# Search lookups by one comparison per query block, own-row sums ahead of the scan, and another place for the carry scatter

**Trace summary.** How to read it: one execution, slowest core, us unless ns; L and a number is a source line. 1 busy time by engine, 2 the same in 40 slices (tenths; PEclk the granted TensorE clock), 3 DMA queues, 4 the chain that set the end, 5 groups by cost and what they waited for, 6 DMA issues and landing times.

```text
span 2951.1 us, 31463 instructions
## 1 busy us (share of the span) xinstructions
PE 1905.9 (65%) x8060; PEld 1409.4 (48%) x8060; DVE 1503.9 (51%) x4252; ACT 824.7 (28%) x2506; POOL 1859.6 (63%) x1820
## 2 busy tenths in 40 slices
PE   1589999999999999994777777777777300000000
PEld 1467777777777777772545445454554200000000
DVE  7997777777546433434333333333333333333387
ACT  0134555555323324321233333323233100000000
POOL 1775545554565247315777777777777777777783
PEclk8689999999768759665555555555555555555555
DMA  5180000000000000001111111111111111111421
GB/s 135 77 340 1 2 2 2 2 2 31 10 11 10 7 9 6 2 3 20 33 30 33 29 35 29 33 30 33 33 30 34 26 19 19 19 19 19 150 69 23
DMA packets 123487, 104.52 MB, mean 35 GB/s; under 512 B 72996, under 2 KB 111999, under 8 KB 118143
## 3 DMA queue, kind: packets, MB, share of 16 engines
q1 hardware_dynamic: 70047, 72.80, 7.6%
q0 software_dynamic: 46288, 16.47, 6.6%
q10 hardware_dynamic: 7056, 14.02, 1.4%
HBM read 41.52 MB, written 61.57 MB: 35 GB/s over the span
## 4 chain that ended last, share of the span: by engine, by line
PE 35%; POOL 26%; DVE 17%; issue 14%; DMA 7%; ACT 1%; POOLq 0%; DVEq 0%; ACTq 0%; SPq 0%
POOL gathered L684 20%; PE bank L1631 10%; DMA gathered<-node_rows,ix_st 6%; PE bank L1718 6%; POOL ends L694 4%; PE bank L1704 4%; PE bank L1685 3%; DVE keys_a L892 3%; DVE keys_b L892 3%; PE bank L1624 2%; POOL gathered L680 2%; PE bank L1663 1%; PE bank L1644 1%; PE bank L1746 1%; PE bank L1584 1%
## 5 line engine op out<-in xcount | busy, mean ns | idle before, releaser
L684 POOL DMA_INDIRECT gathered<-node_rows,ix_st x938 | 909.8, 970 | 300.3 <-issue 276.3
L729 ACT ACTIVATE ring<-bank,cols 128x16 f32<-128x16 f32 x1472 | 371.2, 273 | 676.8 <-PE bank L1631 649.5
L1631 PEld LDWEIGHTS bank<-ring,params 128*128 128x128 f32 x2940 | 499.3, 221 | 126.6 <-ACT ring L729 56.3
L1631 PE MATMUL bank<-ring,params 128*128 128x16 f32 x2940 | 468.2, 272 | 2.2 <-ACT ring L729 2.2
L1361 DVE TENSOR_TENSOR sc_e<-gathered,fil 128x32 f32<-128x32 f32 x134 | 29.2, 218 | 812.7 <-DMA gathered<-node_rows,ix_st 812.7
L650 POOL DMA_INDIRECT area<-keys,line x184 | 201.4, 1095 | 193.6 <-DVE line L1003 139.9
L1806 PE MATMUL bank<-XT,params 128*128 x368 | 217.4, 694 | 159.4 <-ACT area L804 159.4
L1718 PE MATMUL bank<-XT,wr 128*128 128x256 f32 x736 | 276.4, 478 | 33.0 <-DVE ring L1270 28.2
L1820 PE MATMUL bank<-ident,lane_mg 128*128 128x128 f32 x8 | 2.1, 441 | 429.7 <-DVE lane_mg L1404 429.7
L1811 PE MATMUL bank<-params,area 128*128 128x64 f32 x736 | 253.2, 448 | 29.5 <-ACT area L804 29.5
L616 POOL TENSOR_TENSOR ring<-ring 128x256 f32<-128x256 f32 x87 | 86.6, 995 | 278.7 <-DVE ring L1272 274.1
(11 more groups left out here) (382 smaller groups left out, 3417.5 us busy)
## 6 DMA issues: line engine op xcount, KB each, us to landing
states<-lane_src SPq DMA_DIRECT2D x24, 1024.0 KB, 25.3
gathered<-node_rows,ix_st POOLq DMA_INDIRECT x1072, 2.4
states<-dump SPq DMA_DIRECT2D x136, 96.0 KB
experts_out<-area ACTq DMA_DIRECT2D x47, 256.0 KB, 2.0
XT<-experts_out SPq DMA_DIRECT2D x3, 2944.0 KB, 10.4
starts<-lane_src SPq DMA_DIRECT2D x4, 1024.0 KB, 7.1
area<-keys,line POOLq DMA_INDIRECT x184, 2.3
area<-experts_out SPq DMA_DIRECT2D x1, 2944.0 KB, 23.9
```

The source lines that it names most:

```text
L684: pool.indirect_dma_start(G[:, k, u, :], None, table, bass.IndirectOffsetOnAxis(ap=ix_st[:, k, u:u + 1], axis=0))\
L729: act.activation(hs[l][:, c % 3, j * B:(j + 1) * B], bank[STEP_BANK[l][c % 2]][:, j * B:(j + 1) * B], ACT.Tanh, bias=cols[:, B_B + l:B_B + ...
L1631: mm(bank[STEP_BANK[l][c % 2]][:, j * B:(j + 1) * B], aw[:, l, :], before_, start=False, stop=True, skip_group_check=True)\
```

**Timings so far.**

| | us |
|---|---|
| median of the runs | 2953.68 (2939.33 to 2958.94) |
| profiled execution, own time | 2952.84 |
| its span | 2951.1 |
| mean granted clock of TensorE | 0.648 |
| main loop's last rows kept (ACT line 777) | ends at 1355.7 |
| gathers of the scan (GpSimd lines 680 and 684) | 1360.7 to 2746.2 |
| gathers of the ends (GpSimd line 694) | 2753.7 to 2906.0 |

**Task.**

```python
def _L0_attn_ref(x, ...):
    x = jnp.einsum('bsi,hi->bsh', x, in_W) + in_b
    for l in range(2):
        bx = jnp.einsum('bsh,gh->bsg', x, B_W[l]) + B_b[l]
        dx = jnp.einsum('bsh,gh->bsg', x, D_W[l]) + D_b[l]
        def step(h, bxt):
            h = jnp.tanh(h @ A_W[l].T + bxt)
            return (h, h)
        _, hs = jax.lax.scan(step, h0, jnp.swapaxes(bx, 0, 1))
        y = jnp.einsum('bsh,gh->bsg', jnp.swapaxes(hs, 0, 1), C_W[l]) + C_b[l] + dx
        x = _layernorm(x + y, ln_w[l], ln_b[l])
    return jnp.einsum('bsh,oh->bso', x, out_W) + out_b

def _L0_ffn_ref(x, ..., edge_index):          # M = 16*735 nodes, 262144 edges
    h = (x_flat @ W_gat).reshape(M, HEADS, NUM_EXPERTS)
    src = jnp.concatenate([edge_index[0], loops])
    dst = jnp.concatenate([edge_index[1], loops])
    e = jax.nn.leaky_relu(a_src[src] + a_dst[dst], negative_slope=0.2)
    e_max = jax.ops.segment_max(e, dst, num_segments=M)
    ee = jnp.exp(e - e_max[dst])
    denom = jax.ops.segment_sum(ee, dst, num_segments=M)
    alpha = ee / (denom[dst] + 1e-16)
    agg = jax.ops.segment_sum(h[src] * alpha[:, :, None], dst, num_segments=M) + b_gat
    scores = _layernorm(agg, ln_gamma, ln_beta).reshape(M, HEADS, NUM_EXPERTS).mean(1)
    topk_s, topk_i = jax.lax.top_k(scores, 2)
    w = jax.nn.softmax(topk_s, axis=-1)
    for ei in range(NUM_EXPERTS):
        g = jnp.where(topk_i == ei, w, 0.0).sum(-1)
        out = out + g[..., None] * (jax.nn.gelu(x @ W1[ei] + b1[ei]) @ W2[ei] + b2[ei])
    return out
```

**Modification.**

- The search marks with one comparison the nodes that lie behind a row's first key (`rows_behind`, two buffers in turn), where before it marked those between the row's first key and the next row's with two passes. So that the product still picks one row's samples, TensorE first multiplies the samples with a matrix of steps (`row_steps`): each row then holds its difference to the row before. The shift of the rows' first keys by a DMA is gone.
- The plan of slots: while the search runs, its passes on VectorE may stand in 8 of the 16 slots of an iteration (before 12), and TensorE's picks start in slots 0, 5, 6, 9, 11, 12 or 15 alone. Picks 4 to 7 now alternate with `post` 0 to 3; picks 6 and 7 came after the node numbers before.
- After the sort, every odd iteration has three more products on zeros in slot 8; before, iterations below 9 and every eighth had them.
- The nodes' own-row maxima, exponentials and sums (`es`, `base`) are computed on VectorE ahead of the scan rather than behind it, with a smaller buffer for one product in two halves.
- At the end the scatter of the carry stands behind four gathers of ends, before behind 23.

The scan's body is moved in the text, and not changed.

```diff
@@ -413,17 +413,18 @@
 
 
         QUOTA = [1, 1, 1, 1, 1, 1, 1, 0, 0, 1, 1, 1, 1, 0, 0, 1]
+        SEARCH_QUOTA = [1, 0, 0, 0, 0, 1, 1, 0, 0, 1, 1, 1, 1, 0, 0, 1]
+        SEARCH_SLOTS = (0, 5, 6, 9, 11, 12, 15)
         SETUP_STEPS = 12
         BUILD = 11
         PHASES = [("v", BUILD + 1 + 132 - SETUP_STEPS)]
         for m in range(1, 8):
             PHASES += [("v", 1), ("gap", 1), ("t", 4), ("v", 2 * m), ("gap", 1), ("t", 4), ("v", 22)]
-        PHASES += [("sorted", 0), ("l", 7), ("gap", 3), ("l", 1), ("v", 2)]
+        PHASES += [("sorted", 0), ("l", 4), ("s", 1), ("l", 5), ("v", 2)]
 
         def pick(ks):
             phases = []
             for k in ks:
-                phases += [("v", 3), ("gap", 1)]
                 for g in range(len(GROUPS)):
...
@@ -432,9 +433,11 @@
             return phases
 
         POST = [("v", 3), ("l", 1)]
-        PHASES += pick(range(4)) + [("v", 4)] + POST + pick((4,)) + POST + pick((5,)) + POST + [("gap", 6)] + POST
+        PHASES += pick(range(4)) + [("v", 4)]
+        for k in range(4, 8):
+            PHASES += POST + pick((k,))
         PHASES += [("l", 1), ("gap", 4), ("l", 12), ("s", 1), ("l", 8), ("v", 1)]
-        PHASES += pick((6, 7)) + [("gap", 64)] + 4 * POST + [("l", 1), ("gap", (LAST - FIRST) * STEPS), ("v", 1)]
+        PHASES += [("gap", 32)] + 4 * POST + [("l", 1), ("gap", (LAST - FIRST) * STEPS), ("v", 1)]
 
         def plan():
             slots = (LAST - FIRST + 1) * STEPS
...
@@ -446,8 +449,9 @@
                 while n:
                     if at >= slots - 1:
                         return vec, ten, act, sorted_in
+                    quota = QUOTA if sorted_in is None else SEARCH_QUOTA
                     if kind in "vl":
-                        room = 3 * QUOTA[at % STEPS] if at >= 8 * STEPS else 3
+                        room = 3 * quota[at % STEPS] if at >= 8 * STEPS else 3
                         if used < room:
                             vec[at] += 1
                             used, n = used + (3 if kind == "v" else 1), n - 1
@@ -455,6 +459,8 @@
                             at, used = at + 1, 0
                     else:
                         at, used = at + 1, 9 if kind != "gap" else 0
+                        while kind == "s" and at % STEPS not in SEARCH_SLOTS:
+                            at += 1
                         n -= 1
                         if kind == "t":
                             ten[at] += 1
...
@@ -511,8 +517,6 @@
             rows_out(16)
             sp.wait_ge(s_sorted, 1)
             sp.dma_start(keys_d.rearrange("(p n) o -> p (n o)", p=P), KEYS[SORTED][:, :]).then_inc(s_keys, 16)
-            sp.wait_ge(s_rowd, 1)
-            sp.dma_start(rowd[0:P - 1, 1:2], rowd[1:P, 0:1]).then_inc(s_rown, 16)
             rows_out(26)
 
             def shift(r):
...
@@ -604,6 +608,8 @@
             pool.wait_ge(s_total, 1)
             pool.iota(queries[:, :], [[8, PN], [1, P // B], [T, B]], base=0, channel_multiplier=0,
                       allow_small_or_imprecise_dtypes=True).then_inc(s_query, 1)
+            pool.affine_select(out=row_steps, in_=ident[:, :], compare_op=ALU.not_equal, fill=-1.0,
+                               base=1, pattern=[[-1, P]], channel_multiplier=1).then_inc(s_query, 1)
 
 
             roots_by = Steps(pool, s_pol)
...
@@ -689,20 +695,21 @@
                 pool.wait_ge(s_dst[k], rounds * 16 + 16)
             pool.reg_add(last_place, none, P * RL - 1)
 
-            def ends_of(p):
-                for b in range(p * PN, (p + 1) * PN):
+            def ends_of(p, first, end):
+                for b in range(p * PN + first, p * PN + end):
                     pool.indirect_dma_start(ends[:, b, :], None, states_d,
                                             bass.IndirectOffsetOnAxis(ap=place[:, 1, b:b + 1], axis=0),
                                             bounds_check=last_place, oob_is_err=False).then_inc(s_end[p], 16)
 
-            ends_of(0)
+            ends_of(0, 0, 4)
             pool.wait_ge(s_zca, 16)
             pool.wait_ge(s_lout, 1)
             pool.reg_add(last_slot, none, MP - 1)
             pool.indirect_dma_start(carry_d, bass.IndirectOffsetOnAxis(ap=first_u[:, 1:2], axis=0), lane_out[:, :], None,
                                     bounds_check=last_slot, oob_is_err=False).then_inc(s_csc, 16)
+            ends_of(0, 4, PN)
             for p in range(1, PIECES):
-                ends_of(p)
+                ends_of(p, 0, PN)
 
         @block.scalar
         def _(act):
...
@@ -786,6 +793,9 @@
                 act.activation(pex[:, k].rearrange("p a h c -> p (a h c)"), arg[:, k].rearrange("p a h c -> p (a h c)"),
                                ACT.Exp).then_inc(s_exp, 1)
 
+            act.wait_ge(s_barg, 1)
+            act.activation(es[:, :, :, :].rearrange("p k n h -> p (k n h)"), es[:, :, :, :].rearrange("p k n h -> p (k n h)"),
+                           ACT.Exp).then_inc(s_bexp, 1)
             act.wait_ge(s_nrm[3], NCH)
             act.wait_ge(s_lo, 2)
             act.activation(hid[:, 0, :], zeros[:, :], ACT.Copy).then_inc(s_hid, 1)
@@ -817,9 +827,6 @@
                 for k in range(2):
                     exps(i, k)
 
-            act.wait_ge(s_barg, 1)
-            act.activation(es[:, :, :, :].rearrange("p k n h -> p (k n h)"), es[:, :, :, :].rearrange("p k n h -> p (k n h)"),
-                           ACT.Exp).then_inc(s_bexp, 1)
             act.wait_ge(s_larg, 1)
             act.activation(lane_mg[:, 2, :], lane_mg[:, 2, :], ACT.Exp).then_inc(s_lexp, 1)
             for p in range(PIECES):
...
@@ -938,44 +945,41 @@
                 spread = final.bitcast(i32).rearrange("p (s w) -> p s w", w=WIN)[:, :, 0:1].rearrange("p s o -> p (s o)")
                 link(dve.tensor_scalar(smp_i[:, 0, :], spread, 14, 0x7FFF, ALU.logical_shift_right, ALU.bitwise_and))
                 yield
+                dve.wait_ge(s_query, 2)
+                did(dve.tensor_copy(smp_f, smp_i[:, 0, :]))
+                yield
+                me.last()
+                dve.tensor_scalar(rowd[:, :], smp_i[:, 0, 0:1], first_row[:, 0:1], None, ALU.add).then_inc(s_rowd, 1)
+                yield
+                dve.wait_ge(s_rowd, 1)
+                did(dve.tensor_scalar(row8[:, :], piece_off[:, :], -1.0, rowd[:, 0:1], ALU.mult, ALU.add))
+                yield
+                dve.wait_ge(s_diff, 1)
+                link(dve.tensor_copy(smp_i[:, 0, :], bank[7][:, 0:NS]))
+                yield
                 did(dve.tensor_scalar(smp_i[:, 1, :], smp_i[:, 0, :], 0x7F80, None, ALU.bitwise_and))
                 yield
-                did(dve.tensor_scalar(smp_i[:, 2, :], smp_i[:, 0, :], 0x7F, None, ALU.bitwise_and))
-                yield
-                did(dve.memset(rowd[:, 1:2], 1e6))
-                me.last()
-                dve.tensor_scalar(rowd[:, 0:1], smp_i[:, 0, 0:1], first_row[:, 0:1], None, ALU.add).then_inc(s_rowd, 1)
+                link(dve.tensor_scalar(smp_i[:, 2, :], smp_i[:, 0, :], 0x7F, None, ALU.bitwise_and))
                 yield
                 did(dve.tensor_scalar(smpH[:, 0:NS], smp_i[:, 1, :], 1.0, None, ALU.mult))
                 yield
                 did(dve.tensor_scalar(smpL[:, 0:NS], smp_i[:, 2, :], 1.0, None, ALU.mult))
                 yield
-                dve.wait_ge(s_rowd, 1)
-                did(dve.tensor_scalar(row8[:, 0, :], piece_off[:, :], -1.0, rowd[:, 0:1], ALU.mult, ALU.add))
-                yield
-                dve.wait_ge(s_rown, 16)
-                did(dve.tensor_scalar(row8[:, 1, :], piece_off[:, :], -1.0, rowd[:, 1:2], ALU.mult, ALU.add))
-                yield
-                me.last()
-                dve.wait_ge(s_query, 1)
-
-                def row_ends(k):
-                    did(dve.tensor_scalar(below[:, :], queries[:, :], row8[:, 1, k:k + 1], None, ALU.is_le))
+                me.last()
+
+                def rows_behind(k):
+
+                    if k >= 2:
+                        dve.wait_ge(s_sp, (k - 1) * len(GROUPS))
+                    dve.tensor_scalar(behind[k % 2], queries[:, :], row8[:, k:k + 1], None, ALU.is_gt)\
+                       .then_inc(s_oh, 1)
                     yield
                     yield
 
-                yield from row_ends(0)
+                yield from rows_behind(0)
 
                 def pick(k):
                     r, pc = k // 4, k % 4
-                    if k:
-                        dve.wait_ge(s_sp, k * len(GROUPS))
-                    me.last()
-                    dve.scalar_tensor_tensor(out=onehot[:, :], in0=queries[:, :], scalar=row8[:, 0, k:k + 1],
-                                             in1=below[:, :], op0=ALU.is_gt, op1=ALU.mult).then_inc(s_oh, 1)
-                    yield
-                    yield
-                    yield
                     for g, (b0, b1_) in enumerate(GROUPS):
                         n = b1_ - b0
                         got = bank[7][:, 0:n * (NS + 1)].rearrange("p (n s) -> p n s", s=NS + 1)
```

(134 more changed lines are left out.)

1 line of the change is left out of this document (removed).

**Outcome.** The kernel now needs 4.4% less time.

| | before | after |
|---|---|---|
| median of the runs, us | 2948.69 (2939.33 to 2958.94) | 2820.14 (2815.42 to 2822.64) |
| ratio, 95% interval | | 0.9561 (0.9523 to 0.9599) |
| span of the profiled execution, us | 2951.1 | 2817.2 |
| main loop's last rows kept (start), us | 1355.5 | 1227.1 |
| first gather of the scan, us | 1360.7 | 1232.0 |

The kernel became 4.4% faster. Of the 133.9 us between the two spans, 128.4 us are gone by the end of the main loop. From there to the first gather of the scan 0.3 us are saved (5.2 to 4.9), in the scan 0.9 us (1392.97 to 1392.07), and from the first gather of ends to the last instruction 4.3 us (197.4 to 193.1).

A forecast was written before the change was run, and what follows sets the result against it. TensorE and its granted clock were taken to pace the loop, GpSimd the end. From 2954 us, 75 us regained less 15 paid made 60 us, the other terms zero: 2894 us, range 2820 to 2965.

The forecast's parts named there:

- The extra products on zeros hold the clock up: Main loop during the search: three more wide products every odd iteration keep TensorE's clock up for more of the stretch.
- loop term: Main loop, 750 to 1320 us: 75 us come back and 15 are paid, so 60 us less.
- 75 of the 206 us lost to the clock and to waits come back: Main loop, 750 to 1320 us: a guessed 75 us regained of about 206 us lost to clock and search waits.
- The pool: Main loop: about 206 us lost, as 738 ScalarE instructions took 570 us instead of 364 at the earlier rate.
- The share: Main loop: the guess that 75 of the 206 us come back, called the uncertain term.
- One marking pass instead of two shortens waits: Search in the main loop: one VectorE marking pass, and passes kept out of the norms' slots, shorten the recurrence's waits.
- The fear that the narrower slots push the scatters behind the loop's end: Main loop: clock falls as before, zero products lengthen it, search and scatters end late; about 2985 us; slower by over 1%: 0.13.
- The own-row sums cost 3 us ahead of the scan and the end gains 4: Ahead of the scan about 12 us of VectorE sums, roughly 3 showing; at the end faster gathers, about 4 us; together zero.
- some 7 us sooner was forecast: At the end: the first piece's merge starts some 7 us sooner, but GpSimd still sets the end.
- the chances: Whole kernel: faster by over 1% 0.63, within 1% 0.24, slower by over 1% 0.13.

**Why the kernel became faster, and where the prediction was wrong.**

**The main cause.** In the search TensorE had to wait for VectorE, and with the waits it lost its clock. Before, the first product of a group of lookups waited for VectorE's reading of the group before or for its marking pass, nine times and 21.2 us in all between 750 and 1320 us (one wait of 4.6 us is counted by its place behind a marking pass), and the granted clock was 0.69 over that stretch. After, there is no such wait, the clock is 1.00 until about 1060 us, and the loop ends 128.4 us earlier of the 133.9 us between the spans. Waiting alone does this. A version of the changed kernel without the extra products on zeros, and with the lookups' products a slot sooner, ran 2815 us with the clock at 1.00 over 750 to 960 us. Holding one group of products of each lookup behind one small DMA, eight times, gave 2859 us with 5.3 us of recorded waits and a clock of 0.84; two DMAs in a row gave 2902 us, 13.4 us and 0.78. The same eight DMAs, placed so that nobody waited for them, gave 2817 us and 0.98. The Trainium skill says in "TensorE: Matmul & The Clock Gate", section "HAM oscillation — how this bites in real kernels", that a matmul kernel which waits for data between its bursts falls back to the half-rate clock at the waits; its waits there are some 3 to 5 us long. The trace agrees, with 1.00 turning to 0.51 behind a wait of 2.65 us, and shows the same behind shorter ones: with one small DMA the clock went from 1.00 to 0.50 behind 0.83 us.

**Which part of the change did it.** The slots. With the narrower choice of slots alone, the kernel before took 2859 us instead of 2948 us, the search waits were gone, and the loop ended 120.6 us earlier. Of the 21.2 us of waits before, 12.1 us were for readings and 9.1 us for marking passes. For the readings the reason is VectorE's order: slot 1 holds the chain of the inverse roots, and a reading planned in slots 1 to 4 stands behind it; in the changed kernel with the old slots a reading started only as the last root pass ended, at 758.70 us, and TensorE waited 2.33 us for it. The changed kernel with the old slots and without the extra products, so with the new search alone in the loop, reached 2896 us; with the old slots the waits for the search were still 10 us. The slots and the new search together, without the extra products, gave 2812 us, the full gain.

**"The extra products on zeros hold the clock up": wrong.** On this step above all the prediction built its loop term: three more wide products on zeros in every odd iteration of the search were to keep TensorE's clock up. With the products alone the kernel before took 2907 us, 39 us less, so they do help where TensorE waits. Taken out of the changed kernel they left 2812 us against 2820 us, timed beside different runs of the kernel before, with ratios of 0.9557 (0.9506 to 0.9609) and 0.9561 (0.9523 to 0.9599): there they are worth nothing. They were to cost 15 us at most; the medians with and without them differ by 8 us, the ratios by nothing.

**"75 of the 206 us lost to the clock and to waits come back": mis-sized.** The direction was right. The pool was the prediction's reading that 738 instructions of ScalarE took 570 us where 364 us would do at the earlier rate. The changed kernel passes 555 of them in the 300 us from 750 to 1050 us at clock 1.00, at which rate the 738 take 399 us, so by that estimate some 171 us could come back rather than 206. The share was a guess, and it was the term that was mis-sized: the loop gave back 128.4 us net of the products' cost, against 60 us forecast. The prediction put clock and waits side by side and gave the waits no size of their own, when the one makes the other: 21 us of waits stood for some six times as much time. It had looked at clock and busy time by stretch, but not at what TensorE waited for just ahead of the fall, where busy time was 3.80 of 5 us and the clock then went from 1.00 to 0.50.

**"One marking pass instead of two shortens waits": right, and it is worth more than that.** With the old slots the new search brought the waits for it from 21.2 to 10.0 us. With the slots given, the rest of the change but for the extra products is worth 47 us (2859 to 2812 us), and little of that is clock: with the slots alone the loop ended 7.8 us later than in the whole changed kernel, and the scan's first gather stood 39.8 us later. In the version with the slots alone the search ends later, GpSimd's 92 scatters begin at 1148.8 us and run back to back to 1270.1 us, 35.2 us past the last rows kept at 1234.9 us. In the changed kernel they begin at 1047.2 us, and the first gather comes 4.9 us behind the last rows. The fear that the narrower slots push the scatters behind the loop's end was therefore real; the faster search removed it.

**"The own-row sums cost 3 us ahead of the scan and the end gains 4": half right.** The end is 4.3 us shorter, and the carry scatter stands at the fifth place, 5.2 us behind the first gather, without a wait of its own. The last of the four pieces still waits 5.54 us for its gathers (before 5.70 us), so GpSimd sets the pace there, as said. The first piece's merge starts 32.5 us behind the first gather, before 41.1 us (some 7 us sooner was forecast), and now waits for its own gathers (28.56 us) where it waited for the carry (29.50 us). The cost ahead of the scan did not show: from the first gather of the scan to the first of the ends it was 1392.97 us before and 1392.07 after. The Trainium skill, "SBUF — State Buffer", section "SBUF: two separate sides", says that VectorE and GpSimd share a pair of ports as an exclusive lock: where the VectorE operation has two SBUF inputs and the GpSimd operation reads SBUF, the one that comes second waits for the whole of the first. The trace fits it, with passes that are sums or products of two SBUF tiles and gathers that take their addresses from one: gathers that took up to 2.31 us beside the wide own-row passes take 1.00 us at the end now, and one that started 0.07 us behind a VectorE pass of 6.29 us took 7.09 us. The own-row sums and the place of the carry scatter were not run by themselves.

**The range and the chances.** The measured 2820.14 us lies just inside the low end of 2820 to 2965 us, which is luck: the gain, 128.6 us by the medians, is more than twice the 60 us forecast. The sum started at 2954 us, which is one run of the kernel before; the median of its four runs is 2948.69 us.

**What stays open.** From about 1060 us on the clock is at 0.50 for long stretches in the changed kernel too, with TensorE busy for 30.00 of 30 us in one of them, and without a wait for the search. Why it falls there was not tried.

**What to carry to other kernels.**

Where side work is woven into a recurrence that TensorE runs, look at TensorE's own waits ahead of each fall of the clock, and price a wait by the stretch at the low clock that may follow it, not by its length. Place the side work by the order of the engine that answers: a reading planned behind a long chain in VectorE's program makes TensorE wait even if VectorE is mostly idle. Products on zeros were a partial repair here while TensorE waited, and gave nothing once the waits were gone.

**What the runs showed of the hardware.**

How little idleness it takes was not expected. With a group of products of each lookup held behind one small DMA, the recorded waits were at most 1.9 us each and 5.3 us together, and the kernel took 43.8 us more. Behind the first of them, 0.83 us long, the clock stood at 0.50 from 755 to 770 us with TensorE busy for 5.00 of each 5 us, so that it did not come back merely because the engine was occupied. Nor is a wait's length enough to tell: 1.40 us of wait in one version left the clock at 1.00, and 1.43 us at the same place of another, with the same products around it, took it to 0.50. In the kernel before, TensorE's busy share was 91% or more in each 30 us stretch from 750 to 870 us and told nothing of the loss.
